# Weighted sums a further triple of score tiles behind the scores, for most of an attention loop

### What is the reference?

```python
# layer 1: x = x + rwkv(ln(x)) + moe(ln(x))      layer 2, where the change acts:
xn = layernorm(x)
q, k, v = heads(xn @ w_qkv)                       # 16 heads of 8
att = softmax((q @ k.T) / sqrt(8))                # 2048 x 2048 for each head
a = (att @ v) @ w_out
r = sigmoid((mu_r * xn + (1 - mu_r) * prev(xn)) @ W_r)
f = square(relu((mu_k * xn + (1 - mu_k) * prev(xn)) @ W_k)) @ W_v
out = x + a + r * f
```

### What does the change do?

In the steps from the one after triple `tiles_before(1) // W` to the one before `BRANCH` (the second group to the end of the third query block), `lag` is 2 where it was 1: a unit's products are issued one step later against the scores. All other parts stay.

```diff
@@ -1546,7 +1546,7 @@
                 if n == EARLY - 1:
                     pe.wait_ge(S["v_aug_ready"], 2)
                     values(2)
-                lag = 2 if EARLY <= n < EARLY + 3 else 1
+                lag = 2 if EARLY <= n < EARLY + 3 or tiles_before(1) // W < n < BRANCH else 1
                 k, u, ahead = unit
                 while k < GROUPS and unit_end(k, u) < W * (n - lag):
                     if not ahead:
```

### What does the profiler show before the change?

The page is one execution under the profiler, slowest core; times in us unless marked ns, Lnnn a source line. Parts: engine busy times, 40 slices in busy tenths (PEclk is TensorE's granted clock), DMA queues, the critical chain, the costliest instruction groups (busy, mean ns, idle before and its releaser), DMA issues.

```text
span 560.6 us, 10395 instructions
## 1 busy us (share of the span) xinstructions
PE 509.2 (91%) x3875; PEld 163.5 (29%) x3875; DVE 460.0 (82%) x583; ACT 494.4 (88%) x514; POOL 80.7 (14%) x103
## 2 busy tenths in 40 slices
PE   6998998689999999999999998989898999999986
PEld 6547998542111111111111111111111112121212
DVE  7699994673998989898988898998999888989822
ACT  2289775189999999999999999999999999999994
POOL 7247777240010000000000000000000000000000
PEclk9998999799999999999999999999999999999999
DMA  8324664216200000000000000000000000001000
GB/s 255 113 64 127 181 173 104 77 39 163 61 5 2 6 1 6 1 5 4 5 5 2 5 1 6 1 6 0 6 1 6 2 6 0 6 1 43 3 23 20
DMA packets 17234, 21.52 MB, mean 38 GB/s; under 512 B 3324, under 2 KB 10270, under 8 KB 17184
## 3 DMA queue, kind: packets, MB, share of 16 engines
q1 hardware_dynamic: 15712, 18.29, 12.1%
q0 software_dynamic: 1472, 2.56, 1.8%
HBM read 12.51 MB, written 3.60 MB: 29 GB/s over the span
## 4 chain that ended last, share of the span: by engine, by line
PE 35%; ACT 33%; issue 20%; DVE 7%; DMA 3%; POOL 1%; SPq 1%; ACTq 0%; DVEq 0%; POOLq 0%
ACT probs L684 29%; PE psum L1414 15%; PE psum L1452 7%; PE psum L1282 3%; PE psum L1268 2%; DVE region_q L1048 1%; PE psum L1503 1%; PE psum L1501 1%; PE psum L1177 1%; PE psum L1489 1%; DMA buf_b<-rows,take_row 1%; DVE stats L735 1%; ACT region_k L591 1%; ACT region_k L589 1%; SPq L348 1%
## 5 line engine op out<-in xcount | busy, mean ns | idle before, releaser
L684 ACT ACTIVATE probs<-psum 128x1536 f32<-128x1536 f32 x312 | 422.3, 1525 | 5.7 <-PE psum L1452 5.2
L1414 PE MATMUL psum<-probs,v_aug 128*9 128x512 f32 x1868 | 250.8, 595 | 0.0
L1452 PE MATMUL psum<-region_k 32*128 32x512 f16 x1024 | 130.5, 384 | 31.7 <-ACT probs L684 28.3
L1048 DVE SCALAR_TENSOR_TENSOR region_q<-region_q 128x1536 f32<-128x1536 f32 x90 | 157.0, 1745 | 0.9 <-issue 0.4
L1452 PEld LDWEIGHTS psum<-region_k 32*128 32x128 f16 x1024 | 31.4, 91 | 271.8 <-ACT probs L684 237.7
L1030 DVE TENSOR_SCALAR region_q<-psum 128x512 int32<-128x512 f32 x90 | 61.7, 686 | 15.0 <-PE psum L1452 14.7
L1054 DVE SCALAR_TENSOR_TENSOR wkv_in<-region_q 128x1536 f32<-128x1536 f32 x30 | 52.6, 1753 | 0.6
L1414 PEld LDWEIGHTS psum<-probs,v_aug 128*9 128x9 f32 x1868 | 28.9, 88 | 64.1 <-issue 50.5
L1414 PE MATMUL psum<-wkv_in,v_aug 128*9 128x512 f32 x180 | 31.1, 594 | 0.0
L1036 DVE TENSOR_SCALAR region_q<-region_q 128x1536 int32<-128x1536 int32 x30 | 28.8, 960 | 2.1
L1040 DVE TENSOR_SCALAR region_q<-region_q 128x1536 int32<-128x1536 int32 x30 | 28.8, 960 | 1.0
(11 more groups left out here) (190 smaller groups left out, 391.2 us busy)
## 6 DMA issues: line engine op xcount, KB each, us to landing
region_q<-in_expert_w SPq DMA_DIRECT2D x23, 256.0 KB, 2.7
region_k<-wkv_in SPq DMA_DIRECT2D x18, 128.0 KB, 2.7
region_q<-in_expert_w SPq DMA_DIRECT2D x1, 2048.0 KB, 9.7
xs<-in_x SPq DMA_DIRECT2D x4, 256.0 KB, 3.7
rows<-xn SPq DMA_DIRECT2D x4, 256.0 KB, 5.9
buf_b<-moe SPq DMA_DIRECT2D x4, 256.0 KB, 3.8
xn<-y_work SPq DMA_DIRECT2D x60, 16.0 KB
out<-xs SPq DMA_DIRECT2D x3, 256.0 KB, 2.4
```

The lines of the kernel that those rows point to most:

```text
L684: act.activation(pair_probs[:, s:s + w, :], psum[:, b:b + w, :], ACT.Exp, scale=math.log(2.0) / UNIT).then_inc(S["exps_done"], 1)
L1048: step(dve.scalar_tensor_tensor(v_sum, v_sum if i else v_mant, EXP_POLY[i], v_mant, ALU.add, ALU.mult))
L1414: return pe.matmul(bank[6 + k % 2][32 * h:32 * h + HD + 1, :], v_aug[:, kt, HG * (k % G) + h, :], p, start=(kt == 0), stop=(kt == (KM if k ...
L1452: return pe.matmul(bank[b], k_stack[rows, g, P * kt:P * (kt + 1)], q_stack[rows, g, r * CH:(r + 1) * CH], start=True, stop=True)
```

### What were the times without the change?

| | before |
|---|---|
| time, median of 3 (lowest, highest) | 563.37 us (562.46, 564.38) |
| profiled execution, its span | 562.31 us, 560.6 us |
| busy over the span: TensorE, ScalarE, VectorE | 91%, 88%, 82% |
| busy from 280 to 330 us (50 us): TensorE, ScalarE, VectorE | 46.09, 49.59, 42.69 us |
| exponents (L684) | 312 instructions, 422.3 us, mean 1525 ns |

### Did it help?

The edit cost 1.3% of the run time.

| | before | after |
|---|---|---|
| time, median (lowest, highest) | 563.60 us (562.46, 564.38) | 571.23 us (569.55, 572.60) |
| ratio, 95% interval | | 1.0134 (1.0114 to 1.0155) |
| profiled execution, its span | 562.31 us, 560.6 us | 569.55 us, 567.8 us |
| waits of the gate (L669), from 180 to 500 us | 0.6 us, 3 times | 5.1 us, 4 times |
| waits of the exponents (L684), the same stretch | 2.7 us, 10 times | 5.0 us, 15 times |

The change costs 7.6 us, 1.3%. The first fence is from the page after: the busy time of every engine is what it was to within 1%.

A forecast was written before the change was run, and what follows sets the result against it. The prediction took ScalarE to bound the loop; 3.9 us for three gates, 0.3 for the fourth and 0.5 for VectorE's later reads summed to 4.7 us, so 568.0 us, range 565.2 to 571.5.

The forecast's parts named there:

- ScalarE bounds the loop, so only its lost time counts: In the changed loop TensorE's scores wait 183.8 us for exponents, exponents only 2.7 us for scores; only ScalarE's losses count.
- Three gates wait 1.5 us and the fourth 0.2 us: 3.9 + 0.3 us: In ScalarE's queue, three gates idle about 1.5 us instead of 0.2, 3.9 us; the fourth waits and loses overlap, 0.3 us.
- VectorE's later reads hold TensorE: 0.5 us, an estimate: VectorE gets a group's last product 1.34 us later; its later reads of six tiles may hold TensorE, 0.5 us in all.
- the waits behind a mix would stay as they were: A mix and its unit still share a step, so waits behind such a step should stay; no added time.
- upper case: TensorE, nearly full, can't absorb VectorE's later reads; each of eleven groups loses some tenths more, up to 572 us.
- The opposite case: Later products keep TensorE's queue clear, 4 us of waits vanish and cancel the gates, 564.0 us; faster 0.06, within 0.3% 0.10.

### Why was the prediction right in kind and short in size?

The main cause of the slowdown is the gate, ScalarE's one instruction in each group of the second query block that waits for the channel mix. Its place is counted in triples of scores, and the mix that it waits for is counted in units of products. Moving the products by one step parted the two: the gates wait 5.1 us in all instead of 0.6 us. That is 4.5 of the 7.6 us that the change cost; 4.7 us had been forecast for the whole. With the gate moved by one triple on the changed kernel the ratio fell from 1.0134 to 1.0041; with the gate moved the other way on the old kernel, products untouched, it rose to 1.0092 with the same 5.1 us of waits. Both are 5.2 us by the ratios; by the traces, from the 22nd exponent to the 253rd, they are 4.1 and 4.7 us.

- *ScalarE bounds the loop, so only its lost time counts.* Right. From the 22nd to the 253rd exponent the kernel after and those of the experiments follow the sum of the gates' and the exponents' waits to within 0.6 us: 7.1 us more time after the change, 4.5 + 2.3 = 6.8 us more waits. (The exponents waited 5.2 us instead of 2.9 us between 150 and 460 us.) The remaining 0.3 us may be overlap between neighbours lost at each new wait, which was not shown. The Trainium skill, "ScalarE: Activation LUTs", section "What ACT_TABLE_LOAD costs", says that back-to-back ACTIVATEs overlap by about 93 ns; the trace agrees roughly, since an exponent alone takes 1.45 us and a run of 15 takes 20.25 us, (20.25 - 1.45) / 14 = 1.34 us apart, 0.11 us of overlap. The prediction had put it at 0.15 us.
- *Three gates wait 1.5 us and the fourth 0.2 us: 3.9 + 0.3 us.* Right: 1.54 us three times. The fourth waited 0.48 us, not 0.2.
- *VectorE's later reads hold TensorE: 0.5 us, an estimate.* This is the term that was mis-sized, together with the step before it, that the waits behind a mix would stay as they were. With the gate's wait removed, 1.0041 - 1 = 0.4%, 2.3 us, was still lost (1.0 to 3.5 us; 3.0 us in the trace), where the prediction left 0.5 us. Its own upper case, that TensorE can't absorb the later reads and each of eleven groups loses some tenths more, is nearer to what came: 2.3 us are 0.2 us a group.
- *What made it up.* First, TensorE waited for VectorE about 12 us (7.2 us for its read of a six-tile score, L1030, and 4.3 us for its read of a group's products, L1007, from 150 to 460 us) where the two had cost it 0.8 and 0.4 us, and four of those waits reached ScalarE: 0.28, 0.33, 0.71 and 0.33 us, 1.65 us in all. Second, the mix moved against the scores, so other scores now follow it. In three groups these are the triple of heads 2, 3, 2 at the end of a group, which takes 0.60 us instead of 0.39 us, and the wait behind the mix rose there from 0.16 or 0.17 us to 0.36 us, 0.6 us in all. With one new wait of 0.25 us where the lag goes back to 1, and the old waits 0.2 us shorter together, this is the 2.3 us by which the exponents' waits grew. With the gate moved by one triple, six waits behind VectorE reached ScalarE, 2.1 us in all. These shares are read from the waits; no run has one of them alone.
- *Moving the six tiles' scores alone did nothing* (570.62 us). These are the scores of the six tiles of each group whose exponents VectorE takes; moved one step, they stand against the products as before. TensorE's waits for VectorE vanished, but of the 66 such scores in groups 1 to 11 now 62 instead of 23 were issued beside a score of their own head, which uses the same 32 rows of the array; TensorE's busy time rose from 299.1 to 301.0 us between the 22nd exponent and the 253rd, and the exponents still waited 5.2 us. With the gate moved as well the kernel took 564.52 us (1.0025 of before), and with the six tiles also in another order of heads, so that again 23 met their own head, 562.07 us (0.9981 of before, the lag still 2). A wait that disappears from the list is no gain until the bounding engine's waits fall too.
- *The opposite case, that later products clear TensorE's queue and the old waits vanish,* did not show: the waits of the exponents from 150 to 460 us rose from 12 to 17.

### What carries over to other kernels?

When a schedule is shifted, list what is placed by the shifted count and what is placed by another (here triples against units), and look for waits that cross between the two; on an engine that is busy 99% of the loop, a crossing that ends up on the wrong side can cost its whole latency, scores plus mix: 1.5 us at three of the four here. Schedules of this kind are matched in more than one way at once: steps, banks and rows of the array; undoing one match alone may show nothing, as with the six tiles here. Where an engine that is 90% busy gets new waits, price them by what it has left to absorb them, rather than by a few tenths for all.

### What did the runs show of the hardware?

Three or four matmuls of 32 rows and 512 columns take 0.39 to 0.40 us together when each uses other rows of the array, and 0.60 us when two use the same rows. The Trainium skill, "TensorE: Matmul & The Clock Gate", section "The mechanism" under packing small matmuls, says that tiles in different row groups run concurrently; the trace agrees (0.40 us for four, each 0.38 us), and adds the price of one repeated row group, 0.21 us. The granted clock was at its full level, 2.4 GHz, from the 22nd exponent to the 253rd in every kernel (1.00 in the row of that stretch), so it has no part in the differences between them there.
